# Causal mask of a chunked linear-attention block moved from VectorE to GpSimd, with the sums over W1 dealt out anew between VectorE and ScalarE

## The chip, the cores and the metric

One Trainium2 chip, all 8 cores. Each core runs the same program on one of the 8 sequences of the batch; the weights are given to every core and nothing is exchanged. The metric is the device time of the slowest core in microseconds. A core has five engines: PE (TensorE, the matrix engine), DVE (VectorE), ACT (ScalarE), POOL (GpSimd) and SP, which here only issues transfers.

## The reference

Each core computes one layer: `x + attention(xn) + ffn(xn)`, with x of 2048 x 1024.

```
xn = (x - mean(x)) / sqrt(var(x) + 1e-5)
q, k = xn @ Wq.T, xn @ Wk.T            # 16 heads of 16 features
v = xn @ Wv.T                          # 16 heads of 64
f(t) = [1, t / 2, (t x t) / (4 * sqrt(2))]        # 1 + 16 + 256 features
A = tril(f(q) @ f(k).T)
y = A @ v;  y = y / sqrt(mean(y * y) + 1e-5) * g
attention = y @ Wo.T
W' = clip(round(W / mean(abs(W))), -1, 1)         # for W1 and W2, forward value
ffn = gelu(xn @ W1'.T + b1) @ W2'.T + b2          # inner width 4096
```

The product f(q).f(k) of two tokens is a square of q.k plus constants, so within a chunk of 128 tokens the kernel takes `(SC*q.k + BI)^2`, and adds half of everything (the `tril05` product) for the rest. mean(abs(W1)) needs a pass over the whole of W1 before the first weight can be made ternary.

## The kernel before

**Attention, steps 0 to 31 (`for i in range(NI)` in every stream).** Eight heads are handled in steps 0 to 15, the other eight in steps 16 to 31; a step is one chunk of 128 tokens. In step i PE makes the scores of 8 heads (`scores`, tile pSS or pW, L1063). ACT squares them into `Am` (L921), a tile of 128 x 8 x 128 in bf16 with two buffers. DVE multiplies `Am` by the triangle `tril` in place (L752). PE meanwhile adds the contribution of the earlier chunks (`y_before`, L1076 to L1092), updates the running state (`update`, L1111, L1116) and makes the next step's keys, values and query features (`own`, L976, L988; `spread_q`, L1000). Then `y_within` (L1101) multiplies the masked `Am` with the values; it waits for the mask (dMK). From step 19 on `proj_out(i-3)` follows (L1135, 16 matmuls), which DVE copies out (`empty_wo`, L686). In steps 16 and 17 DVE also scales the output weights (L791). In steps 0 to 9 DVE normalizes the tokens that are still missing (L551, L552, L564). PE, ACT, DVE and SP run their own hand-written lists of instructions in order; a semaphore count joins them. PSUM is shared out in "units": two pairs of banks take turns, and a unit may be filled only when the unit two before it was emptied.

**Queries in block form.** Once in four steps (in steps 2, 5, 9, 13, 17, 21 and 25) PE makes the q and k of the next block B of 512 tokens (L965), DVE empties them to `qkT` (L636), and small transfers copy each of 8 heads into the block-diagonal `qblk` (L361, `q_block`) and 2 larger ones the raw q into `qf1` (L388, `q_raw`, semaphore dQR). PE needs `qblk` at the scores of step 4B and `qf1` at `y_before(4B)` (L1087). For B up to 4, POOL issues 6 of the 8 `qblk` transfers (`q_share`) and SP 2; for B of 5 to 7 SP issues all 8. Behind them on SP stand `q_raw`, the transposes of y (L395) and the writes of `rst` (L402), one after another.

**Loads on POOL.** POOL issues the 1 MB parts of W1 and W2 in the order of `LOADS`, into two buffers `stg` (L534). Each waits until the part two before it is used. Parts a1 0 to 15 are the pass for the mean: DVE sums parts 0 to 5 in steps 10 to 15 (L690) and ACT parts 6 to 15 in steps 16 to 25 (L904), at the end of the step. t1 and t2 are the parts again, made ternary by DVE (L714, L717); the first two t1 parts are done in halves in steps 28 to 31.

**Feed-forward.** From about 305 us on PE does `up` (L1200) and `down` (L1222), 1024 matmuls each, while ACT does the gelu and DVE makes the weights ternary.

The lines that decide the order around the change, for ACT and for PE:

```
            e.wait_ge(pYD, i + 1)
            e.activation(ysq[:], pY[:, 512 * b:512 * b + 512],
                         AF.Square).then_inc(aYS, 1)
            if i in A1_ACT:
                n = len(A1_DVE) + A1_ACT.index(i)
                abs_sum(("a1", n), C_A1 + n, sA1)
```
```
        def y_within(i):
            b = i % 2
            yb = pY[:, 512 * b:512 * b + 512]
            e.wait_ge(dMK, i + 1)
```

Of the kernel before, what the change touches and what calls it, by code (L numbers as in the profile page):

```python
# [168 lines left out]
def build_program():  # L169
# [298 lines left out]
    def gp_stream(e):  # L468
# [26 lines left out]
        for n in range(2):
            slot(n)
            e.dma_start(out=wv[:, 1, 4 * n:4 * n + 4, :],
                        in_=wv_d[1, 4 * n:4 * n + 4].rearrange("k p f -> p k f")
                        ).then_inc(dV1[n], 16)
# [6 lines left out]

        q_block(e, 1, range(2, 8), dQP)
        slot(4)
        wo_in(0)
        q_block(e, 2, range(2, 8), dQP)  # L510
        wo_in(1)
        slot(6)
        wo_in(2)
        slot(7)
        e.dma_start(out=wqk[:, 1, :, :], in_=wqk_d[1]).then_inc(dQK[1], 16)
        slot(8)
        for n, (kind, u) in enumerate(LOADS):
            if (kind, u) in Q_BEFORE:
                q_block(e, Q_BEFORE[(kind, u)], range(2, 8), dQP)
            if (kind, u) == ("a1", 2):  # L520
                slot(10)
                wo_in(3)
                e.dma_start(out=b2bc[:], in_=b2_d.broadcast_to([128, D])).then_inc(dB2, 16)
            before = [m for m in range(n) if STG[m] == STG[n]]
            if before:
                was, wu = LOADS[before[-1]]
                if was == "a1" and wu < len(A1_DVE):
                    e.wait_ge(sA1D, wu + 1)
                elif was == "a1":
                    e.wait_ge(sA1, wu + 1 - len(A1_DVE))  # L530
                else:
# [754 lines left out]
```

## Time and profile before

| | before |
|---|---|
| median of 3 runs (lowest to highest) | 763.61 us (760.34 to 764.1) |
| the profiled execution, slowest core | 763.98 us, span 762.5 us (core 4) |
| spans of the 8 cores | 756.2 to 762.5 us |
| mean granted TensorE clock of the cores | 0.984 to 0.993 |
| attention (to the first `up`) | about 305.6 us |
| PE / DVE / ACT / POOL busy | 689.0 / 423.4 / 252.7 / 61.6 us |

The span runs from the first to the last instruction of a core. The profiled execution was 1.5 us longer than its span, and 0.4 us above the median. Times in the rows are us from the span's start. "L921" is a line of the kernel. A releaser is what ended an engine's wait. PE's matmuls are pipelined, so their starts say more than their ends.

### The profile page before, as it was taken

Reading aid. Unit: us, or ns where it says so; the run is one execution under the profiler, and the core shown is the slowest. Engines: PE = TensorE matmul, PEld = TensorE weight load, DVE = VectorE, ACT = ScalarE, POOL = GpSimd, SP = SyncE. Lnnn points to the kernel's source line nnn. Section 1 sums busy time; section 2 is a strip of 40 time slices with the busy share of each in tenths; the row PEclk is TensorE's granted clock in tenths of the full one; section 3 lists DMA queues with packets and bytes.
Section 4 is the critical chain, followed back from the end, with each engine's and each line's share of the span. In section 5 each row is a group of like instructions: output and inputs, shape, how many; then the busy total and the mean of one; then the engine's idle time right before and its main releaser. Section 6 shows DMA issues by size and latency. Waiting matters only on the chain.

```text
span 762.5 us, 11450 instructions; the slowest of 8 cores (756.2 to 762.5 us)
## 1 busy us (share of the span) xinstructions
PE 689.0 (90%) x3995; PEld 337.4 (44%) x4050; DVE 423.4 (56%) x651; ACT 252.7 (33%) x332; POOL 61.6 (8%) x95
## 2 busy tenths in 40 slices
PE   2777888887788887999999999999999999999998
PEld 1344544544444444444444444444444444444443
DVE  6678665777556565366646536351564555401554
ACT  3456676658767443223232323332100000000000
POOL 3001202121100000000000001100010000000000
PEclk9999999999999999999999999999999999999999
DMA  8875282958759524559776613633354666300674
GB/s 173 193 154 101 62 158 56 211 157 212 171 171 245 183 70 126 142 206 284 240 262 197 219 55 124 207 112 110 111 185 146 190 218 213 97 1 18 206 226 159
DMA packets 65414, 121.49 MB, mean 159 GB/s; under 512 B 22096, under 2 KB 28112, under 8 KB 65360
## 3 DMA queue, kind: packets, MB, share of 16 engines
q1 hardware_dynamic: 46880, 64.52, 28.6%
q0 software_dynamic: 18480, 56.24, 27.0%
q8 instruction: 35, 0.57, 0.3%
q14 instruction: 19, 0.16, 0.1%
HBM read 103.30 MB, written 16.78 MB: 157 GB/s over the span
## 4 chain that ended last, share of the span: by engine, by line
PE 81%; ACT 6%; issue 5%; DVE 3%; DMA 3%; SPq 2%; DVEq 0%; ACTq 0%
PE pST L1200 8%; PE pSS L1200 7%; PE pW L1200 7%; PE pY L1222 7%; PE pST L1222 7%; PE pSS L1222 7%; PE pW L1222 7%; PE pY L1200 7%; PE pSS L976 4%; PE pW L1135 3%; PE pW L976 3%; PE pSS L965 3%; PE pSS L1135 2%; ACT Am L921 2%; PE pW L965 1%
## 5 line engine op out<-in xcount | busy, mean ns | idle before, releaser
L1222 PE MATMUL pW<-w2t,hT 128*128 128x512 bf16 x251 | 65.4, 379 | 0.3
L1222 PE MATMUL pY<-w2t,hT 128*128 128x512 bf16 x250 | 65.2, 379 | 0.4
L1222 PE MATMUL pST<-w2t,hT 128*128 128x512 bf16 x251 | 65.3, 379 | 0.3
L1222 PE MATMUL pSS<-w2t,hT 128*128 128x512 bf16 x251 | 65.3, 379 | 0.3
L1200 PE MATMUL pST<-xnT,w1t 128*128 128x512 bf16 x272 | 61.5, 379 | 0.0
L1200 PE MATMUL pSS<-xnT,w1t 128*128 128x512 bf16 x256 | 57.9, 379 | 0.4 <-DVE consts L700 0.4
L1200 PE MATMUL pW<-xnT,w1t 128*128 128x512 bf16 x256 | 57.9, 379 | 0.0
L1200 PE MATMUL pY<-xnT,w1t 128*128 128x512 bf16 x240 | 54.2, 379 | 0.0
L714 DVE TENSOR_SCALAR w1t<-stg,consts 128x2048 bf16<-128x2048 f32 (+1 forms) x18 | 21.0, 1164 | 52.8 <-PE pY L1200 52.5
L534 POOL DMA_DIRECT2D stg<-w1r x32 | 24.5, 767 | 308.5 <-DVE w1t L717 192.9
L714 DVE TENSOR_SCALAR w2t<-stg,consts 128x2048 bf16<-128x2048 f32 x16 | 20.5, 1283 | 44.5 <-PE pY L1200 26.6
L835 DVE TENSOR_TENSOR res<-res,b2bc 128x512 f32<-128x512 f32 x32 | 22.1, 691 | 40.1 <-DMA res<-res_scr 40.1
L1200 PEld LDWEIGHTS pST<-xnT,w1t 128*128 128x128 bf16 x272 | 26.6, 98 | 32.1
L695 DVE TENSOR_REDUCE consts<-stg 128x1 f32<-128x2048 f32 x16 | 36.0, 2279 | 7.1 <-DMA stg<-w2r 7.1
L717 DVE SCALAR_TENSOR_TENSOR w1t<-stg,consts,w1t 128x2048 bf16<-128x2048 f32 (+1 forms) x18 | 38.1, 2114 | 1.9
L1222 PEld LDWEIGHTS pY<-w2t,hT 128*128 128x128 bf16 x256 | 25.1, 98 | 30.5 <-issue 0.5
L717 DVE SCALAR_TENSOR_TENSOR w2t<-stg,consts,w2t 128x2048 bf16<-128x2048 f32 x16 | 37.6, 2352 | 1.7
L1200 PEld LDWEIGHTS pSS<-xnT,w1t 128*128 128x128 bf16 x256 | 25.0, 98 | 30.5 <-issue 0.5
L1200 PEld LDWEIGHTS pW<-xnT,w1t 128*128 128x128 bf16 x256 | 25.1, 98 | 30.2
L1222 PEld LDWEIGHTS pW<-w2t,hT 128*128 128x128 bf16 x256 | 25.1, 98 | 30.2
L1222 PEld LDWEIGHTS pST<-w2t,hT 128*128 128x128 bf16 x256 | 25.0, 98 | 30.3
L1222 PEld LDWEIGHTS pSS<-w2t,hT 128*128 128x128 bf16 x256 | 25.1, 98 | 30.1
(186 smaller groups left out, 1035.5 us busy)
## 6 DMA issues: line engine op xcount, KB each, us to landing
stg<-w1r POOLq DMA_DIRECT2D x32, 1024.0 KB, 7.1
stg<-w2r SPq DMA_DIRECT2D x16, 1024.0 KB, 8.8
stg<-w2r POOLq DMA_DIRECT2D x16, 1024.0 KB, 6.4
xr<-x SPq DMA_DIRECT2D x16, 512.0 KB, 5.6
res_scr<-rst SPq DMA_DIRECT2D x16, 512.0 KB, 3.6
res<-res_scr SPq DMA_DIRECT2D x32, 256.0 KB, 4.2
xs<-x SPq DMA_DIRECT2D x32, 256.0 KB, 4.3
out<-osb SPq DMA_DIRECT2D x32, 256.0 KB, 2.8
```

The costliest lines, as they stand in the source:

```text
L534: e.dma_start(out=stg[:, STG[n], :].rearrange("p (m f) -> p m f", m=4, f=512), in_=src.rearrange("m p f -> p m f")).then_inc(dL[STG[n]], 16)
L695: e.tensor_reduce(cc(C_A2 + n), stg2[:, n % 2, :], AX, ALU.add, apply_absolute_value=True).then_inc(sA2, 1)
L714: e.tensor_single_scalar(dst, src, cc(col + 1), ALU.is_lt).then_inc(sTA, 1)
L717: last = e.scalar_tensor_tensor(dst, src, cc(col), dst, ALU.is_gt, ALU.subtract)
L835: e.tensor_tensor(res[:, n % 2, :], res[:, n % 2, :], b2bc[:, dh * 512:dh * 512 + 512], ALU.add).then_inc(dRB, 1)
L921: e.activation(Am[:, b, :, :].rearrange("p h f -> p (h f)"), banks(("s", i)), AF.Square, bias=cc(C_BI), scale=SC).then_inc(aW, 1)
L965: mm = e.matmul(dst, wqk[:, hf, kd, o:o + 128], xnT[:, t0:t0 + 4, kd, :], start=(kd == 0), stop=(kd == KD - 1))
L976: mm = e.matmul(dst, xnT[:, c, kd, :], wv[:, hf, kd, :], start=(kd == 0), stop=(kd == KD - 1))
L1135: mm = e.matmul(bank(key, dh), yT[:, c, k, :], wo[:, k, 512 * dh:512 * dh + 512], start=(k == 0), stop=(k == KD - 1))
L1200: mm = e.matmul(ps[:, 512 * half:512 * half + 512], w1t[:, j % 6, kd, :], xnT[:, 4 * tb:4 * tb + 4, kd, :], start=(kd == 0), stop=(kd == K ...
L1222: return e.matmul(out_bank(n), hT[:, j, 128 * t:128 * t + 128], w2t[8 * dh + j // 4][:, j % 4, :], start=(j == 0), stop=(j == NJ - 1))
```

## The change

DVE no longer multiplies by the triangle. POOL does an index select on `Am` in place (`affine_select`: element j of partition p is kept where j - p >= 0, else 0) in each of the 32 steps, and the `tril` tile goes. POOL's list is written out by steps: first the select of step i, then what it issues in step i. Of the 8 `qblk` transfers of a block SP now issues 4 and POOL 4, for all seven blocks; POOL issues its four behind the select of the step after `qk`. The sums of W1 stay in steps 10 to 25, but of parts 6 to 15 every second one (6, 8, 10, 12, 14, in steps 16, 18, 20, 22, 24) goes from ACT to DVE. The loads for them are issued at fixed steps: 0 and 1 in step 8, part n in step 9 + n.

```diff
-Q_BEFORE = {("a1", 1): 3, ("a1", 5): 4}
+GP_Q = {3: 1, 6: 2, 10: 3, 14: 4, 18: 5, 22: 6, 26: 7}
+GP_LOADS = {8: [0, 1], 25: [16], 26: [17], 30: [18]}
+for _n in range(2, 16):
+    GP_LOADS[9 + _n] = GP_LOADS.get(9 + _n, []) + [_n]
...
-A1_DVE = list(range(10, 16))
-A1_ACT = list(range(16, 26))
+A1_SLOT = list(range(10, 26))
+A1_DVE = list(range(6)) + list(range(6, 16, 2))
+A1_ACT = list(range(7, 16, 2))
...
-    def q_share(B):
-
-        return 6 if B <= 4 else 0
+    Q_SHARE = 4
...
-                q_block(e, i // 4 + 1, range(8 - q_share(i // 4 + 1)), dQS)
+                q_block(e, i // 4 + 1, range(8 - Q_SHARE), dQS)
...
+        def load(n):
+            kind, u = LOADS[n]
             before = [m for m in range(n) if STG[m] == STG[n]]
             if before:
                 was, wu = LOADS[before[-1]]
-                if was == "a1" and wu < len(A1_DVE):
-                    e.wait_ge(sA1D, wu + 1)
+                if was == "a1" and wu in A1_DVE:
+                    e.wait_ge(sA1D, A1_DVE.index(wu) + 1)
                 elif was == "a1":
-                    e.wait_ge(sA1, wu + 1 - len(A1_DVE))
+                    e.wait_ge(sA1, A1_ACT.index(wu) + 1)
...
+        for i in range(NI):
+
+            am = Am[:, i % 2, :, :]
+            unit_emptied(e, ("s", i))
+            e.affine_select(am, am, [[0, 8], [1, 128]], ALU.is_ge, 0.0, base=0,
+                            channel_multiplier=-1).then_inc(gMK, 1)
...
+            if i in GP_Q:
+                q_block(e, GP_Q[i], range(8 - Q_SHARE, 8), dQP)
...
+            for n in GP_LOADS.get(i, []):
+                load(n)
+        for n in range(19, len(LOADS)):
+            load(n)
...
-            unit_emptied(e, ("s", i))
-            e.tensor_tensor(Am[:, b, :, :], Am[:, b, :, :],
-                            tril[:].unsqueeze(1).broadcast_to([128, 8, 128]),
-                            ALU.mult).then_inc(dMK, 1)
...
-            if i in A1_DVE:
-                n = A1_DVE.index(i)
+            if i in A1_SLOT and A1_SLOT.index(i) in A1_DVE:
+                n = A1_SLOT.index(i)
                 abs_sum(("a1", n), C_A1 + n)
...
-            if i in A1_ACT:
-                n = len(A1_DVE) + A1_ACT.index(i)
+            if i in A1_SLOT and A1_SLOT.index(i) in A1_ACT:
+                n = A1_SLOT.index(i)
                 abs_sum(("a1", n), C_A1 + n, sA1)
...
-            e.wait_ge(dMK, i + 1)
+            e.wait_ge(gMK, i + 1)
```

**ACT, from the square of y of step 18 to the scores' square of step 19.** Before (L904 is the sum over a part of W1, L889 and L890 are the squares of the raw q):

```order
L944 ACTIVATE ysq<-pY 128x512
L904 ACTIVATE stg,consts<-stg 128x2048
L889 ACTIVATE qf_88<-pSS 32x512
L890 ACTIVATE qf_88<-pSS 32x512
L921 ACTIVATE Am<-pW,consts 128x1024
```

And in the changed kernel, whose lines are numbered one higher there:

```order
L945 ACTIVATE ysq<-pY 128x512
L890 ACTIVATE qf_88<-pSS 32x512
L891 ACTIVATE qf_88<-pSS 32x512
L922 ACTIVATE Am<-pW,consts 128x1024
```

The sum is gone from between them; the same holds between steps 16 and 17, where L944, L904 and L921 stood in a row.

**SP, from the last transposes before block 6 to the writes behind it (steps 19 to 22).** Before:

```order
L402 DMA res_scr<-rst 128x1024
L395 DMA_TRANSPOSE yT<-ytm 128x4x128
L361 DMA qblk<-qkT 16x512 x8
L388 DMA qf_88<-qkT 64x512 x2
L402 DMA res_scr<-rst 128x1024
L395 DMA_TRANSPOSE yT<-ytm 128x4x128
```

Now:

```order
L408 DMA res_scr<-rst 128x1024
L401 DMA_TRANSPOSE yT<-ytm 128x4x128
L367 DMA qblk<-qkT 16x512 x4
L394 DMA qf_88<-qkT 64x512 x2
L408 DMA res_scr<-rst 128x1024
L401 DMA_TRANSPOSE yT<-ytm 128x4x128
```

Half of the small transfers stand in front of `q_raw` and of the write of `rst`; the order is else the same.

**POOL, steps 17 to 20, in the changed kernel** (before, these were only the rows of stg, one behind another):

```order
L524 AFFINE_SELECT Am<-Am 128x1024
L517 DMA stg<-w1r 128x4x512
L524 AFFINE_SELECT Am<-Am 128x1024
L367 DMA qblk<-qkT 16x512 x4
L517 DMA stg<-w1r 128x4x512
L524 AFFINE_SELECT Am<-Am 128x1024
L517 DMA stg<-w1r 128x4x512
```

Each load, with the wait for its buffer, now stands between two selects, and the four transfers of `qblk` stand behind the select of step 18.

## Rows read from the trace of the kernel before

**Rows 1.** Page, part 1: busy us, share of the span, instructions

```profile
PE 689.0 (90%) x3995; PEld 337.4 (44%) x4050; DVE 423.4 (56%) x651; ACT 252.7 (33%) x332; POOL 61.6 (8%) x95
```

**Rows 2.** Waits of PE, 164 to 303 us: engine line, waited for, us, times, longest

```profile
PE pY L1101 <- DVE Am L752: 5.6, 3, 3.1
PE pW L1000 <- ACT Am L921: 4.2, 3, 2.4
```

**Rows 3.** Timeline of ACT, squares of steps 15, 26 and 28: start us, us

```profile
165.34 1.12 ACT L921 ACTIVATE Am<-pW,consts 128x1024 bf16<-128x1024 f32 x1
...
252.71 1.11 ACT L921 ACTIVATE Am<-pSS,consts 128x1024 bf16<-128x1024 f32 x1 [4.17 <-PE pSS L1063]
...
269.91 1.11 ACT L921 ACTIVATE Am<-pSS,consts 128x1024 bf16<-128x1024 f32 x1 [2.59 <-PE pSS L1063]
```

**Rows 4.** Timeline of PE, `y_within` of steps 15, 26 and 28

```profile
167.40 0.39 PE L1101 MATMUL pY<-vk,Am 128*128 128x64 bf16 x8 [1.32 <-DVE Am L752]
...
254.76 0.39 PE L1101 MATMUL pY<-v,Am 128*128 128x64 bf16 x8
...
273.64 0.40 PE L1101 MATMUL pY<-vk,Am 128*128 128x64 bf16 x8
```

**Rows 5.** Timeline of DVE, mask of step 26

```profile
253.92 0.69 DVE L752 TENSOR_TENSOR Am<-Am,tril 128x1024 bf16<-128x1024 bf16 x1 [0.34 <-ACT Am L921]
```

**Rows 6.** Groups of POOL by shape: count, busy us, mean ns, idle before

```profile
L361 POOL DMA_DIRECT2D qblk<-qkT x24 | 11.6, 494 | 66.3 <-DVE qkT L636 66.3
...
L481 POOL MEMSET qf<- 128x2048 bf16 x1 | 1.8, 1808 | 0.0
```

**Rows 7.** Timeline of ACT, steps 16 to 19

```profile
175.42 1.94 ACT L904 ACTIVATE stg<-stg 128x2048 f32<-128x2048 f32 x1
...
177.31 1.14 ACT L921 ACTIVATE Am<-pW,consts 128x1024 bf16<-128x1024 f32 x1
...
189.24 1.90 ACT L904 ACTIVATE stg<-stg 128x2048 f32<-128x2048 f32 x1
...
192.32 1.11 ACT L921 ACTIVATE Am<-pW,consts 128x1024 bf16<-128x1024 f32 x1
```

**Rows 8.** Timeline of DVE: a sum over W1, emptying of block 5, mask of step 18

```profile
169.62 2.28 DVE L690 TENSOR_REDUCE consts<-stg 128x1 f32<-128x2048 f32 x1
...
184.70 1.23 DVE L636 CAST qkT<-pSS 128x1024 bf16<-128x1024 f32 x1 [2.41 <-PE pSS L965]
...
187.42 0.69 DVE L752 TENSOR_TENSOR Am<-Am,tril 128x1024 bf16<-128x1024 bf16 x1
```

**Rows 9.** Timeline of PE, steps 20 and 24

```profile
201.48 0.38 PE L1087 MATMUL pY<-st,qf 128*128 128x256 bf16 x2 [2.44 <-DMA qf<-qkT]
...
236.96 0.38 PE L988 MATMUL pSS<-KX,qkT 128*128 128x512 bf16 x1 [1.50 <-DVE rst L686]
```

**Rows 10.** Timeline of SP's queue, blocks 5 and 6

```profile
186.00 5.93 SPq L361 DMA_DIRECT2D qblk<-qkT  x8
192.04 1.17 SPq L388 DMA_DIRECT2D qf<-qkT  x2
...
227.68 0.99 SPq L402 DMA_DIRECT2D res_scr<-rst  x1
```

**Rows 11.** Timeline of DVE, step 24, and second half of a ternary part, step 30

```profile
235.48 1.22 DVE L686 COPY rst<-pSS 128x1024 f32<-128x1024 f32 x1 [2.98 <-DMA res_scr<-rst]
...
298.04 1.28 DVE L717 SCALAR_TENSOR_TENSOR w1t<-stg,consts,w1t 128x1024 bf16<-128x1024 f32 x1
```

**Rows 12.** Timelines of ACT and PE, step 31

```profile
296.40 1.11 ACT L921 ACTIVATE Am<-pSS,consts 128x1024 bf16<-128x1024 f32 x1 [2.59 <-PE pSS L1063]
...
300.07 0.39 PE L1101 MATMUL pY<-vk,Am 128*128 128x64 bf16 x8 [3.10 <-DVE Am L752]
```

**Rows 13.** Critical chain of 0 to 340 us, a piece of step 2: start us, us

```profile
44.18 0.68 DVE consts L551
```

**Rows 14.** Busy time by stretch: us, PE, PEld, DVE, ACT, POOL busy, granted clock

```profile
198.90:209.10 10.20, 7.63 (x57) 4.46 (x58) 5.18 (x12) 5.70 (x9) 1.04 (x2) 0.83 0.96 196
```

More of the change, by code:

```diff
@@ L95, in square_unit @@
     return ("qv" if 2 <= B <= 4 else "qg", B)
-N_FIRST = 18
-N_SETUP = 27
+N_FIRST = 17
+N_SETUP = 26
 def unit_table():
@@ L149 @@
 ORD = [STG[:n + 1].count(STG[n]) for n in range(len(LOADS))]
-Q_BEFORE = {("a1", 1): 3, ("a1", 5): 4}
+GP_Q = {3: 1, 6: 2, 10: 3, 14: 4, 18: 5, 22: 6, 26: 7}
+GP_LOADS = {8: [0, 1], 25: [16], 26: [17], 30: [18]}
+for _n in range(2, 16):
+    GP_LOADS[9 + _n] = GP_LOADS.get(9 + _n, []) + [_n]
+GP_LOADS[25] = [16]
+GP_LOADS[26] = [17]
 T_PE = 4
-A1_DVE = list(range(10, 16))
-A1_ACT = list(range(16, 26))
+A1_SLOT = list(range(10, 26))
+A1_DVE = list(range(6)) + list(range(6, 16, 2))
+A1_ACT = list(range(7, 16, 2))
 def updates(i):
@@ L234, in build_program @@
     KX = at("KX", [128, 8, 64], BF16, 196.5)
-    tril = at("tril", [128, 128], BF16, 197.5)
     tril05 = at("tril05", [128, 128], BF16, 197.75)
@@ L302, in build_program @@
     dL = [S("dL0"), S("dL1")]
-    sIO = S("sIO"); sMS = S("sMS"); sSU = S("sSU")
+    sIO = S("sIO"); gMK = S("gMK"); sMS = S("sMS"); sSU = S("sSU")
     sLB = S("sLB"); sLA = S("sLA"); sLS = S("sLS"); sLR = S("sLR"); sXN = S("sXN")
@@ L312, in build_program @@
     sA1 = S("sA1"); sA1D = S("sA1D"); sA2 = S("sA2"); aG = S("aG")
-    dQM = S("dQM"); dMK = S("dMK"); dW = S("dW"); dKF = S("dKF"); dRD = S("dRD"); dRC = S("dRC")
+    dQM = S("dQM"); dW = S("dW"); dKF = S("dKF"); dRD = S("dRD"); dRC = S("dRC")
     dNM = S("dNM"); dS1 = S("dS1"); sTR = S("sTR"); sTH = S("sTH"); sTC = S("sTC")
@@ L491, in gp_stream @@
                         ).then_inc(dV0[n], 16)
-        def slot(i):
-            e.wait_ge(dMK, i + 1)
[L495 to L499, printed above, removed]
         def wo_in(n):
@@ L505, in wo_in @@
             ).then_inc(dWO, 16)
[L507 to L523, printed above, removed]
+        def load(n):
+            kind, u = LOADS[n]
             before = [m for m in range(n) if STG[m] == STG[n]]
@@ L535, in gp_stream @@
                         in_=src.rearrange("m p f -> p m f")).then_inc(dL[STG[n]], 16)
+        for i in range(NI):
[3 more added lines that the diff above has]
+                            channel_multiplier=-1).then_inc(gMK, 1)
+            if i < 2:
+                e.dma_start(out=wv[:, 1, 4 * i:4 * i + 4, :],
+                            in_=wv_d[1, 4 * i:4 * i + 4].rearrange("k p f -> p k f")
+                            ).then_inc(dV1[i], 16)
+            if i in GP_Q:
+                q_block(e, GP_Q[i], range(8 - Q_SHARE, 8), dQP)
+            if i in (4, 5, 6, 10):
+                wo_in({4: 0, 5: 1, 6: 2, 10: 3}[i])
+            if i == 7:
+                e.dma_start(out=wqk[:, 1, :, :], in_=wqk_d[1]).then_inc(dQK[1], 16)
+            if i == 10:
+                e.dma_start(out=b2bc[:], in_=b2_d.broadcast_to([128, D])).then_inc(dB2, 16)
+            for n in GP_LOADS.get(i, []):
+                load(n)
+        for n in range(19, len(LOADS)):
+            load(n)
     def vec_stream(e):
@@ L579, in vec_stream @@
         pub(e.tensor_single_scalar(htmp[:], hio[:], 0.0, ALU.is_ge))
-        pub(e.tensor_single_scalar(tril[:], t2, 0.0, ALU.is_ge))
         fence()
@@ L1056, in scores @@
                 else:
-                    shares = [q_share(n) for n in range(1, B + 1)]
-                    e.wait_ge(dQS, 16 * (8 * B - sum(shares)))
-                    if shares[-1]:
-                        e.wait_ge(dQP, 16 * sum(shares))
+                    e.wait_ge(dQS, 16 * (8 - Q_SHARE) * B)
+                    e.wait_ge(dQP, 16 * Q_SHARE * B)
                 k_ready(e, B)
@@ L1098, in y_within @@
             yb = pY[:, 512 * b:512 * b + 512]
-            e.wait_ge(dMK, i + 1)
+            e.wait_ge(gMK, i + 1)
             for h in range(8):
```

## The prediction

> **What bounds the kernel now.** I read the page first. PE is busy for 689.0 of 762.5 us and DVE for 56% [rows 1], and the feed-forward has next to no idle time of PE, so whatever the change does happens before about 305 us. There I took the waits of PE, then the timelines of the four engines side by side. Two waits name the path that is touched: `y_within` on the mask (5.6 us in 3 pieces) and the query features on ACT's square (4.2 us) [rows 2].
>
> The wait list hides most of it. From the start of ACT's square to the start of `y_within` it is 2.06 us in step 15 and 2.05 us in step 26 [rows 3, 4]. I find the same 2.05 to 2.06 in eight steps: 15, 16, 19, 21, 22, 23, 25 and 26, and 2.20 in step 17. It is a sum: mask starts 1.21 behind the square (253.92 - 252.71), takes 0.69, and PE follows 0.15 later [rows 3, 4, 5]. So in these eight steps the mask's length is on the path one for one, although nothing is booked as a wait: the eight feature matmuls between are released by the same square and end at the same time. In step 28 the distance is 3.73 (269.91 to 273.64) [rows 3, 4], because the values' projection lies between; there 1.7 us are free. Steps 3 to 14 have 3.4 to 4.4 us, so 1.4 us or more.
>
> **The price of the select, T.** No row of before shows a POOL instruction that reads SBUF. Bounds: a memset of 128x2048 takes 1808 ns [rows 6]; half of it, for 1024 elements, is 0.90 us, and a select can't be much under what only writes. If reading, comparing and writing each went at that pace it would be 2.7 us. The memset is the nearest row, same engine and same bytes written; I take a third more for the read and the compare, **T = 1.2 us**, and keep 0.9 and 2.7. `y_within` is then ready 2.56 us behind the square, 0.51 later than now.
> A rule speaks against the move. The Trainium skill (GPSIMD Engine Reference, section 3.1) has this engine at about 1.8 cycles of 1.2 GHz per element in a tight loop and 2.6 with two inputs, and section 4.1 leaves elementwise work to VectorE. My estimates by that page are 1.5 and 2.2 us plus a start; the sum below would come to about 761 and 770 instead of 758. No run here shows it.
>
> **Steps 15 to 19.** Removed: ACT's sums in steps 16 and 18. Before, the square of step 17 started at 177.31 behind a sum that began at 175.42, and that of step 19 at 192.32 [rows 7]. Without the sum each starts 1.9 us earlier, as its scores and y squares were there: gain 3.8. Step 18: the mask waited for DVE, which was emptying block 5 from 184.70 on and then scaled the output weights until 187.42 [rows 8]. POOL isn't in that queue: square at 185.12, select at 186.33 + 1.2 = 187.5 against 188.11, gain 0.6. Added: 0.51 in steps 15, 16 and 19, 0.36 in step 17, together -1.9. PE is 2.5 us ahead when step 19 ends. DVE's 2.28 us sums [rows 8] in steps 16 and 18 replace the mask's 0.69. In step 16 this makes DVE late: 2.28 + 1.7 for the weights in front of step 17's work puts the emptying of block 5 where it was (my count: 0.1 to 0.2 later), which keeps the keys of step 19 back; the second gain, behind ACT, is not touched. That is in the 2.5.
>
> **Step 20.** Here PE waited 2.44 us for the raw q of block 5 [rows 9]. SP issued 8 small transfers from 186.00 in 5.93 us and only then, at 192.04, the two raw ones [rows 10]. With 4 of them it gets there 3.4 us earlier (one of the last four took 1.5). They lay beside a 1 MB load of POOL and took 8.5 us against a median of 2.3; I leave them that slow, since POOL now issues its four (494 ns each, [rows 6]), then the load, at about the same time. PE could gain 2.5 + 2.44 = 4.9, the transfer allows 3.4. **Through step 20: -3.4.** What is lost by T in steps 15 to 19 is covered up to 1.5 us by this.
>
> **Steps 21 to 26.** Steps 21, 22, 23, 25, 26: +0.51 each, +2.6. The sums taken from ACT in steps 20, 22 and 24 were hidden there (ACT waited for PE behind them); on DVE they stand behind the copy of `rst` and end before the next step's state product is wanted, by 1 us or more, so nothing. Step 24: the copy of `rst` stood until 235.48 for the write before it, which SP issued at 227.68 behind the eight transfers of block 6 [rows 10, 11]. It is issued 2.5 us or more earlier now, so the 1.50 us wait of PE [rows 9] goes, and next comes the select itself at 2.56 instead of 3.55: -1.5 with the ACT copy behind it. POOL's transfers for `qblk` are wanted a step and a half later and hide.
>
> **Steps 27 to 31.** 27 to 30: zero, cover 1.7 us at T = 1.2 by 1.2 (gone beyond T = 2.4). Step 31: the mask stood behind DVE's ternary half, which ran from 298.04 on, and PE waited 3.10 us [rows 11, 12]. POOL would start at 296.40 + 1.21 = 297.6 and release PE at 298.95 instead of 300.07: -1.1.
>
> **Steps 0 to 10.** DVE's chain (statistics, then normalizing) is on the path in steps 1 and 2 [rows 13]; two masks of 0.6 us (start to start) leave it: -1.2. For block 1, SP issues 4 small transfers instead of 2 and POOL starts behind a select; both land about when they did, with PE then busy or waiting for ACT: zero, at most +0.5. The loads 0 and 1 both go in step 8, earlier than now; later ones wait for a sum that ended before their step's select. Where such a wait were late it would hold the next select; I find none, since the sum of step i ends before the square of step i + 1 does, or within 1 us.
>
> **Clock.** In 198.9 to 209.1 the granted clock was 0.83, behind the wait of step 20, so part of the stretch ran at 1.2 GHz instead of 2.4 [rows 14]; 0.17 of 10.2 us is 1.7. I count half of it back: -0.9.
>
> **Sum.** -3.4 + 2.6 - 1.5 - 1.1 - 1.2 - 0.9 = **-5.5 us**. The profiled execution took 763.98 (span 762.5), 0.4 over the median of 763.6; against the median this gives **758 us**. The feed-forward is PE's own, so it carries over whole. About 0.5% (3.8 us) is what a measurement of this kernel can tell from no change.
>
> **Rivals.**
> 1. *The select is long.* With T beyond 1.5 the cover of step 20 is used up, and eight steps plus 24 and 31 pay. At T = 1.7: 2.4 gained through step 20, 5.05 lost in 21 to 26, 1.0, 0.6, 1.2 and 0.5 gained elsewhere: about 763, no change. At T = 2.3: steps 15 to 19 turn from +2.5 to -3.0, `y_within` of step 20 is 2 late, 8.0 more in 21 to 26, small gains left of 0.5: **about 772**, slower. It decides from T = 2.0 on. For: POOL's rows are all writes, three operations per element may not fit in one pass. Against: iotas and memsets here run at 0.9 ns per element.
> 2. *The two engines get into each other's way.* In steps 29 to 31 the select starts while DVE makes ternary halves of 0.7 and 1.3 us (298.04, [rows 11]). If one has to wait for the other, the select of step 31 ends no earlier than the mask did (1.1 lost), and steps 29 and 30 pay about 0.5 each; with it, some of the 1.2 of the early steps: **about 761**. The Trainium skill (SBUF — State Buffer, section Who interferes with whom) says just this: the port pair shared by the two is an exclusive lock, taken for a whole instruction, against DVE instructions with two SBUF inputs or in a two-port mode. In steps 15 to 26 DVE then works on PSUM tiles and one-input sums, where the rule sees no conflict.
> 3. *The gains are absorbed.* DVE's extra sums delay the state product or emptying of block 5 by more than I count, or the raw q lands as late as before: 2 to 3.4 of the gain go, **about 761**.
> 4. *More is gained.* T near 0.9 (-1.5 to -2), the raw q lands in 2.3 us (-1.5), the clock stays up (-0.8): **about 754**.
>
> **How the numbers follow.** Forecast (756 to 760) 0.36; rival 4 0.15; rivals 2 and 3 together 0.17, a third of it still beyond the 0.5% bound; rival 1 with T from 1.4 to 2.0 0.14, with T over 2.0 0.18. The forecast's upper edge, 759.8 to 760, is a loss of a few hundredths. Faster: 0.15 + 0.33 + 0.06 = 0.54. Slower: 0.18. Same: the rest, 0.28. The range goes from 752 to 768: below are the best cases together, above it the T over 2.1.
>
> **What would show it.** Right: selects of 1.0 to 1.4 us; `y_within` 2.4 to 2.7 behind the square in the eight steps; squares of steps 17 and 19 directly behind ACT's small work; the wait for the raw q under 2 us; no `rst` wait in step 24; attention ending 4 to 7 us earlier. Wrong: selects over 2 us, or of changing length beside DVE's L645 to L663 and L717, waits of POOL for a sum in front of a select, the raw q still 8 us behind block 5's emptying, or PE waiting for the state product (L765) in steps 17, 21, 23 or 25.

## The result, and the profile after

The changed kernel took 760.97 us (median of 14 runs, 758.37 to 762.8) against 763.21 us for the kernel before (14 runs, 759.1 to 764.92) on the same chip. The ratio is 0.9971, 95% interval 0.9957 to 0.9984: 2.2 us faster, less than half of the 5.5 us forecast, and inside the bound of 0.5% that was set for "no change".

| | before | after |
|---|---|---|
| profiled execution: span of the slowest core | 762.5 us (core 4) | 759.2 us (core 5) |
| spans of the 8 cores | 756.2 to 762.5 us | 753.8 to 759.2 us |
| step 15 to step 31, median of cores | 128.8 us | 126.2 us |
| step 15 to step 31, highest core | 131.1 us | 130.6 us |

The last two rows are from the start of ACT's square of `Am` of step 15 to that of step 31, the stretch on which most of the forecast rests. Four cores gained 3.6 to 4.9 us there (0, 2, 4 and 6, which had waited for the raw q before), cores 3 and 7 gained 0.9 and 0.6, and cores 1 and 5 lost 3.4 and 2.7. So the highest value hardly moved, and the metric is the slowest core.

In the two profiled executions the slowest core nevertheless gained 3.3 us. Core 5 after, against core 4 before: 0.4 us later at the square of step 0, 0.4 less to step 15, 0.5 less from step 15 to 31, and 2.9 less from the square of step 31 to the end. Of these 2.9, 1.05 is the select of step 31. Some 1.5 are the 16 matmuls behind it, on core 4 before, core 5 after and core 0 after (the first row shows 15 of them):

```profile
300.64 5.08 PE L1135 MATMUL pW<-wo_sb,yT 128*128 128x512 bf16 x15 [0.18 <-issue]
```
```profile
298.95 3.61 PE L1134 MATMUL pW<-wo_sb,yT 128*128 128x512 bf16 x16
```
```profile
294.43 5.30 PE L1134 MATMUL pW<-wo_sb,yT 128*128 128x512 bf16 x16
```

The granted clock in 300 to 310 us was 0.83 on core 4 before and 1.00 on core 5 after. Core 0 of the changed kernel waited the same 2.06 us in front of these matmuls as core 5, and there they are slow. So this part can't be credited to the change.

The page of the changed kernel, busy time and the group of the select (as [rows 1], and the new work on POOL):

```profile
PE 691.8 (91%) x4050; PEld 335.8 (44%) x4050; DVE 417.8 (55%) x623; ACT 243.4 (32%) x322; POOL 99.1 (13%) x131
...
L524 POOL TENSOR_SCALAR_AFFINE_SELECT Am<-Am 128x1024 bf16<-128x1024 bf16 x32 | 35.3, 1104 | 208.4 <-ACT Am L922 208.4
```

A select takes 1.10 us on average, close to the 1.2 us of the prediction. The waits of PE and ACT in 24 to 303 us, core 5 (what waited, for what, us in total, times, longest):

```profile
PE pY L1100 <- POOL Am L524: 9.4, 13, 2.1
...
ACT stg L905 <- DMA stg<-w1r: 7.5, 3, 4.2
```

The first looks worse than [rows 2], but much of it is the 0.43 us by which the select is longer, which in many steps now shows as a wait, where the feature matmuls covered all of the mask before. The second is new: ACT, which has one sum over a part of W1 every second step, now waits for the part to arrive. The three engines around steps 17 to 20 on core 5, timeline (start us, us, operation, idle before and what ended it); ACT first:

```profile
182.43 1.91 ACT L905 ACTIVATE stg<-stg 128x2048 f32<-128x2048 f32 x1 [2.38 <-DMA stg<-w1r]
184.25 0.18 ACT L905 ACTIVATION_READ_ACCUMULATOR stg<-stg 128x1 f32 x1
184.34 1.09 ACT L922 ACTIVATE Am<-pW,consts 128x1024 bf16<-128x1024 f32 x1
...
189.32 1.11 ACT L922 ACTIVATE Am<-pW,consts 128x1024 bf16<-128x1024 f32 x1
...
197.72 1.91 ACT L905 ACTIVATE stg<-stg 128x2048 f32<-128x2048 f32 x1 [4.24 <-DMA stg<-w1r]
199.53 0.19 ACT L905 ACTIVATION_READ_ACCUMULATOR stg<-stg 128x1 f32 x1
199.63 1.09 ACT L922 ACTIVATE Am<-pW,consts 128x1024 bf16<-128x1024 f32 x1
```

POOL:

```profile
173.67 1.09 POOL L524 TENSOR_SCALAR_AFFINE_SELECT Am<-Am 128x1024 bf16<-128x1024 bf16 x1 [5.20 <-ACT Am L922]
174.71 0.76 POOL L517 DMA_DIRECT2D stg<-w1r  x1
...
185.56 1.21 POOL L524 TENSOR_SCALAR_AFFINE_SELECT Am<-Am 128x1024 bf16<-128x1024 bf16 x1 [4.92 <-ACT Am L922]
186.73 1.98 POOL L367 DMA_DIRECT2D qblk<-qkT  x4
188.70 0.80 POOL L517 DMA_DIRECT2D stg<-w1r  x1
```

PE:

```profile
195.59 0.59 PE L1062 MATMUL pW<-qblk,qkT 128*128 128x512 bf16 x2
...
200.97 0.61 PE L1001 MATMUL pW<-qkT,L 128*128 128x128 bf16 x8 [3.26 <-ACT Am L922]
```

Read from the end. PE waits 3.26 us for the square of step 20. Its scores were there at 196.2 (195.59 + 0.59), but ACT stands at the sum of part 9, the last thing it does in step 19, and that part lands only at 197.7. POOL issued its load at 188.70: behind the select of step 18, which itself waits for ACT's square, and behind four small transfers. Its buffer had been free since ACT's sum of part 7 ended at 184.34; before the change the load went out right behind that sum. The 1 MB then takes 8.9 us. Part 7 (load at 174.71, sum at 182.43) is the same on a smaller scale. A late part costs differently from core to core: ACT waits 1.8 to 4.2 us for part 9, and the interval from the square of step 19 to that of step 20 is 7.4 to 10.3 us, against 6.6 before. On the two cores where PE's wait behind it was longest (2.48 us on core 1, 3.26 on core 5) the next 16 matmuls are slow as well, core 5:

```profile
202.42 5.30 PE L1134 MATMUL pSS<-wo_sb,yT 128*128 128x512 bf16 x16
```

The granted clock is 0.83 there in 200 to 210 us, and interval 20 is 8.6 us on these two cores against 6.95 on the other six.

What came as forecast: PE's wait for the raw q of block 5 [rows 9] is gone on all cores (the interval from the square of step 20 to that of 21 has a median of 6.95, before it was 9.9 to 10.2 on cores 0, 2, 4 and 6), that for `rst` in step 24 [rows 11] too, and step 31 is 1.05 us shorter: square at 295.97, `y_within` 2.62 behind it, against 3.67 in [rows 12].

```profile
298.59 0.39 PE L1100 MATMUL pY<-vk,Am 128*128 128x64 bf16 x8 [2.06 <-POOL Am L524]
```

Steps 0 to 14 took what they took before (137.5 us from square 0 to square 15, before 137.6). One of these intervals has to be known for what follows. Interval 2, from the square of step 2 to that of step 3, takes 12.5 us on some cores and 13.8 to 15.4 on others, often in the same execution. In it PE waits 2.3 us for ACT, the same on every core, and then makes the q and k of block 1 with 16 matmuls. Core 2 and core 0 of the changed kernel:

```profile
51.17 3.61 PE L966 MATMUL pSS<-xnT,wqk_sb 128*128 128x512 bf16 x16 [2.27 <-ACT xnT L873]
```
```profile
51.90 5.30 PE L966 MATMUL pSS<-xnT,wqk_sb 128*128 128x512 bf16 x16 [2.28 <-ACT xnT L873]
```

The granted clock in 45 to 55 us is 1.00 on core 2 and 0.86 on core 0. Before, none of the eight cores had the short form, after the change three did, and five in e1_loads_first. Differences of 1 to 3 us between single cores or executions can come from here alone.

### The profile page after: what moved, and what is told of

Same layout as the page of the kernel before. It is cut to its first block, busy times and chain, and to the rows that moved or that the text cites. A ratio compares the mean times of both kernels' runs of the same rounds, so it can differ in the third digit from the quotient of the medians.

```text
span 759.2 us, 11498 instructions; the slowest of 8 cores (753.8 to 759.2 us)
## 1 busy us (share of the span) xinstructions
PE 691.8 (91%) x4050; PEld 335.8 (44%) x4050; DVE 417.8 (55%) x623; ACT 243.4 (32%) x322; POOL 99.1 (13%) x131
## 4 chain that ended last, share of the span: by engine, by line
PE 81%; ACT 6%; DMA 5%; issue 4%; DVE 2%; POOL 2%; SPq 0%; ACTq 0%; DVEq 0%; POOLq 0%
PE pST L1199 8%; PE pY L1221 7%; PE pSS L1199 7%; PE pST L1221 7%; PE pW L1199 7%; PE pW L1221 7%; PE pSS L1221 7%; PE pY L1199 7%; PE pSS L977 4%; PE pW L1134 4%; PE pW L977 4%; PE pSS L1134 3%; ACT Am L922 3%; DMA xr<-x 2%; PE pSS L966 2%
## 5 line engine op out<-in xcount | busy, mean ns | idle before, releaser
L524 POOL TENSOR_SCALAR_AFFINE_SELECT Am<-Am 128x1024 bf16<-128x1024 bf16 x32 | 35.3, 1104 | 208.4 <-ACT Am L922 208.4
L722 DVE SCALAR_TENSOR_TENSOR w1t<-stg,consts,w1t 128x2048 bf16<-128x2048 f32 (+1 forms) x18 | 39.9, 2219 | 1.9
```

The source lines that it names most:

```text
L524: e.affine_select(am, am, [[0, 8], [1, 128]], ALU.is_ge, 0.0, base=0, channel_multiplier=-1).then_inc(gMK, 1)
L722: last = e.scalar_tensor_tensor(dst, src, cc(col), dst, ALU.is_gt, ALU.subtract)
```

## The experiments

Each kernel is the changed one with one edit, or several where told. "Distance" is from ACT's square to `y_within`, "interval i" from the square of step i to that of step i + 1, both medians of the 8 cores of a profiled execution unless said otherwise. The kernel before ran beside each; ratios are to it.

**e1_loads_first.** The loads of the parts that ACT sums are issued in front of the select of their step, not behind it.

```diff
+GP_EARLY = {9 + _n: _n for _n in (7, 9, 11, 13, 15)}
+for _i in GP_EARLY:
+    GP_LOADS[_i] = [m for m in GP_LOADS[_i] if m != GP_EARLY[_i]]
...
+            if i in GP_EARLY:
+                load(GP_EARLY[i])
             unit_emptied(e, ("s", i))
```

> The changed kernel, but the loads of W1 parts 7, 9, 11, 13 and 15 stand in front of their step's select on POOL instead of behind it (and behind the four qblk transfers in steps 18 and 22). Theory L (late parts: ACT stands 2.4 and 4.2 us for parts 7 and 9 in the profiled core, and the squares of steps 18 and 20 stand behind those sums): these loads go out 2.8 and some 4 us earlier, ACT's waits for them fall under 0.5 us, the interval of the squares of steps 19 to 20 falls from a median of 8.0 us to 6.6 to 7.1 and that of the worst core from 10.3 to about 7; time 2 to 3.5 us below the changed kernel: 757.5 to 759, ratio to the kernel before 0.992 to 0.995. Rival D (DVE's extra sums and the weights' scaling bound steps 16 to 20): intervals and time stay, ratio 0.997. Rival C (the loads are slow because of what lies beside them, not because of their place): ACT waits as long as now, ratio 0.996 to 0.998.

Measured: 759.65 us, ratio 0.9938 (0.9918 to 0.9957). Interval 19 is 6.97 (6.96 to 7.17 over the cores; 7.43 to 10.31 in the changed kernel), interval 20 6.96 to 7.00, and step 15 to 31 125.3 to 125.7 us on every core. ACT on core 5:

```profile
178.41 1.91 ACT L910 ACTIVATE stg<-stg 128x2048 f32<-128x2048 f32 x1 [0.26 <-DMA stg<-w1r]
...
190.95 1.94 ACT L910 ACTIVATE stg<-stg 128x2048 f32<-128x2048 f32 x1
```

The second sum finds its part there (4.24 us of wait before), the first waits 0.26. The place of five loads in POOL's list is all that differs, so the late loads are the cause of what was missing in steps 17 to 20. It is 4.7 us under before by ratio, near the sum that was forecast. Against the changed kernel that is 2.5 us, with intervals of the ratios that just touch (0.9957), while on the slowest core of the stretch the traces say 4.8 us (130.6 to 125.7). The slowest core is now another one, core 7, and what it lost was lost in interval 2: 15.3 us against 12.5 on five others.

**e2_sums_back.** The sums of parts 6 to 15 all on ACT again.

```diff
-A1_DVE = list(range(6)) + list(range(6, 16, 2))
-A1_ACT = list(range(7, 16, 2))
+A1_DVE = list(range(6))
+A1_ACT = list(range(6, 16))
```

> The changed kernel, but ACT sums all parts 6 to 15 again, DVE only 0 to 5. If taking the sums from ACT in steps 16 and 18 was worth what the squares' intervals say (16 to 17: 5.43 to 3.54, 18 to 19: 7.2 to 6.0), they go back to 5.4 and 7.2 and the time rises; but with slower steps the late parts 7 and 9 come in time again. Theory L: of the 3.1 us, 1.5 to 2.5 were given back at the late parts, so this version is only 0.5 to 1.5 us slower than the changed kernel, ratio 0.998 to 1.000, intervals 17 to 18 and 19 to 20 back at 7.3 and 6.9 or less. Rival D: the whole 3 us or more are lost, ratio 1.001 or more.

Measured: 762.86 us, ratio 0.9981 (0.9965 to 0.9996). Interval 16 is 5.43 again (3.54 in the change): the sum in front of the square of step 17 costs its 1.9 us one for one. Interval 18 is 6.96 against 6.01, and interval 19 7.04. Interval 20 stays at 6.96 and 24 without the `rst` wait. So of the two sums in which the prediction saw a gain, the first is worth 1.9 us and the second about 1. The rest of the second goes to a new wait, which is in the changed kernel and in e1_loads_first, and neither before nor here: in step 18 DVE, which did a sum and the output weights before, is late in emptying block 5. Changed kernel, core 5, PE:

```profile
185.30 0.38 PE L989 MATMUL pSS<-KX,qkT 128*128 128x512 bf16 x1 [1.10 <-DVE qkT L641]
```


**e3_select_twice.** Every select is done two times, the second behind the first.

```diff
             e.affine_select(am, am, [[0, 8], [1, 128]], ALU.is_ge, 0.0, base=0,
-                            channel_multiplier=-1).then_inc(gMK, 1)
+                            channel_multiplier=-1).then_inc(gM0, 1)
+            e.wait_ge(gM0, i + 1)
+            e.affine_select(am, am, [[0, 8], [1, 128]], ALU.is_ge, 0.0, base=0,
+                            channel_multiplier=-1).then_inc(gMK, 1)
```

> The changed kernel with every select done twice, the second waiting for the first. The sum of the prediction says that the select's length is on the path one for one in the eight steps with only the feature matmuls in between (15, 16, 19, 21, 22, 23, 25, 26), and now also in 17, 18, 20, 24 and 31, which read 2.5 to 2.7 us: 1.09 to 1.2 us more in each, so +13 times 1.15 = 15 us, ratio 1.014 to 1.018; in steps 28 to 30 the distance goes from 3.73 to at most 3.8. If only the booked waits counted (9.4 us in 13 waits) the same steps pay, so this prices the slope; a ratio under 1.008 would say that the steps take it up elsewhere.

Measured: 784.88 us, ratio 1.0257 (1.0224 to 1.029), by the ratios 22 us more than the change, where 15 were expected. The distance is 3.70 in most of steps 15 to 26 (3.90 in 15, 3.84 in 18), 1.22 more, one for one as the prediction had it. In 29, 30 and 31 it is 4.65, more than expected in each of them. And the steps lose more than the distance: intervals 21 and 22 have medians of 13.27 and 11.57 us against 10.41 and 8.67, so 2.9 us each for 1.22 of select. Not on all cores, though: on cores 3 and 4 they are 11.64 and 9.89, which is 1.22 more and nothing else. Step 21, `y_within` and the 16 matmuls behind it, core 1 and then core 4:

```profile
217.06 0.43 PE L1103 MATMUL pY<-v,Am 128*128 128x64 bf16 x8 [1.73 <-POOL Am L527]
217.49 5.18 PE L1137 MATMUL pSS<-wo_sb,yT 128*128 128x512 bf16 x16
```
```profile
215.63 0.39 PE L1103 MATMUL pY<-v,Am 128*128 128x64 bf16 x8 [1.73 <-POOL Am L527]
215.97 3.61 PE L1137 MATMUL pSS<-wo_sb,yT 128*128 128x512 bf16 x16
```

Busy time and granted clock of interval 21 on core 1 and on core 4 (us from:to, length, PE, PEld, DVE, ACT, POOL busy, granted clock, DMA share, GB/s):

```profile
213.36:226.65 13.29, 11.52 (x74) 5.43 (x73) 7.57 (x13) 5.79 (x8) 2.94 (x3) 0.87 0.41 130
```
```profile
211.93:223.57 11.64, 9.87 (x74) 5.08 (x73) 7.58 (x13) 5.79 (x9) 2.94 (x3) 1.00 0.50 154
```

Same kernel, same execution, same wait of 1.73 us: where the granted clock stayed at 1.00 the step costs 1.22 more, and where part of it ran at 1.2 instead of 2.4 GHz some 1.7 us come on top. In the changed kernel the granted clock of core 5 is 1.00 in 210 to 303. So the clock is what makes 2.9 out of 1.22.

**e4_half.** In steps 15, 16 and 19 to 26 DVE multiplies heads 0 to 3 and POOL selects heads 4 to 7; `tril` is built again.

```diff
+    def mask_dve(i):
+        return 4 if i in (15, 16) or 19 <= i <= 26 else 0
...
+            if k < 8:
+                e.affine_select(am[:, k:8, :], am[:, k:8, :], [[0, 8 - k], [1, 128]],
+                                ALU.is_ge, 0.0, base=0,
+                                channel_multiplier=-1).then_inc(gMK, 1)
...
+            if k:
+                unit_emptied(e, ("s", i))
+                e.tensor_tensor(Am[:, b, 0:k, :], Am[:, b, 0:k, :],
+                                tril[:].unsqueeze(1).broadcast_to([128, k, 128]),
+                                ALU.mult).then_inc(dMK, 1)
```

> The changed kernel, but in steps 15, 16 and 19 to 26 DVE masks the first four heads by multiplication (about 0.4 us) and POOL selects the other four (0.55 to 0.6 us). If the select's length is the price, y_within stands 2.0 to 2.1 us behind the square in these ten steps instead of 2.48, gain 0.4 us in each: 3.5 to 4 us less steps that wait for the late parts anyway (19, 20), so 2.5 to 4 us below the changed kernel, ratio 0.992 to 0.994. Rival: the two engines' accesses exclude one another (DVE multiply with two inputs in SBUF beside a select): then the two halves come one behind the other, distance 2.3 to 2.5, ratio 0.996 to 0.998.

Measured: 762.93 us, ratio 0.9992 (0.9973 to 1.0012): the gain of the change is gone. That is neither what was expected (0.992 to 0.994) nor its rival (0.996 to 0.998). Most of these steps have a distance of 2.39 (2.48 in the change), but 19, 21 and 25 have 3.2 to 3.5. Core 1, step 21, DVE and then PE:

```profile
205.35 2.28 DVE L703 TENSOR_REDUCE consts<-stg 128x1 f32<-128x2048 f32 x1
207.54 0.42 DVE L767 TENSOR_TENSOR Am<-Am,tril 128x512 bf16<-128x512 bf16 x1
```
```profile
208.10 0.39 PE L1117 MATMUL pY<-v,Am 128*128 128x64 bf16 x8 [1.50 <-DVE Am L767]
```

DVE's half stands behind its own sum of part 10; POOL's half had been done at 206.5. That is what the whole select buys: it isn't in DVE's line. The second thing shows where both halves start together, in step 23 (DVE, then POOL):

```profile
225.88 0.89 DVE L767 TENSOR_TENSOR Am<-Am,tril 128x512 bf16<-128x512 bf16 x1
```
```profile
225.87 0.62 POOL L530 TENSOR_SCALAR_AFFINE_SELECT Am<-Am 128x512 bf16<-128x512 bf16 x1 [4.96 <-ACT Am L936]
```

The same multiply takes 0.42 us by itself and 0.89 here. It ends 0.28 us behind the select (226.77 against 226.49), so most of the time beside the select was lost to it. Halving the work between these two engines saves 0.09 to 0.17 us of distance where both are free.

**e5_mask_dve.** e1_loads_first, and DVE multiplies in all steps (`mask_dve` returns 8).

> This is e1_loads_first (loads of parts 7, 9, 11, 13, 15 ahead) with the triangle multiplied by DVE again in every step; the deal of the sums, the q transfers and the loads stay. It prices the move of the mask by itself. Theory (select costs 0.43 us in each step whose distance from ACT's square to y_within is free of cover, and relieves only steps in which DVE is late): distance back to 2.05 in steps 15, 16, 20, 22, 24, 26 (0.43 gained each, 2.6 together); but the masks of steps 17, 19, 21, 23 and 25 now stand behind DVE's 2.28 us sums (and the rst copy in 19 to 25): there 3.3 to 3.7 us instead of 2.48, about 1 us lost each (4 to 5), step 18 0.4 to 0.6 lost, step 31 1.05 lost. Sum 3 to 4 us slower than e1_loads_first, 763 us. Rival (the move of the mask is of no use anywhere, its price of 0.43 is all there is): 2 to 3 us faster than e1_loads_first, 757 us. Second rival (DVE's freed time in steps 0 to 9 was worth something): intervals 0 to 9 longer by over 0.5 us together.

Measured: 768.83 us, ratio 1.0058 (1.0035 to 1.0081), some 9 us slower than e1_loads_first, more than twice what was expected. The second rival is settled only in part. On the cores where the clock stayed up in interval 2, intervals 0 to 9 sum to 94.4 to 94.6 us with either engine doing the mask (cores 0 and 7 here, five cores of e1_loads_first), and interval 1 is 6.75 everywhere, so DVE's freed time as such buys nothing. The medians are 95.8 here and 94.5 there, over the rival's 0.5, and that difference is nearly all in interval 2. Whether the mask's place changes how often the clock falls there, one execution of each doesn't show. Distances are 2.05 in steps 15, 16, 20, 22, 24 and 26 and 3.65 to 3.81 in 19, 21 and 25, as expected; step 23 keeps 2.10. Two things were missed. Step 17 has 6.06: on DVE its mask stands behind the sum of part 6 and the scaling of the output weights. Core 2, DVE and then PE:

```profile
177.03 2.28 DVE L708 TENSOR_REDUCE consts<-stg 128x1 f32<-128x2048 f32 x1
179.23 1.79 DVE L811 TENSOR_SCALAR wo_sb<-wo_sb,consts 128x1024 bf16<-128x1024 bf16 x4
180.94 0.67 DVE L772 TENSOR_TENSOR Am<-Am,tril 128x1024 bf16<-128x1024 bf16 x1
```
```profile
181.76 0.51 PE L1122 MATMUL pY<-v,Am 128*128 128x64 bf16 x8 [3.82 <-DVE Am L772]
182.31 5.07 PE L985 MATMUL pSS<-xnT,wqk_sb 128*128 128x512 bf16 x16
...
211.71 0.39 PE L1122 MATMUL pY<-v,Am 128*128 128x64 bf16 x8 [1.77 <-DVE Am L772]
212.04 5.30 PE L1156 MATMUL pSS<-wo_sb,yT 128*128 128x512 bf16 x16
```

And behind such a wait the 16 matmuls that follow take 5.07 and 5.30 us, where 16 such matmuls take 3.61 at full clock (core 5 of the changed kernel above); the granted clock is 0.86 in 175.70 to 187.91 and 0.87 in 207.97 to 221.33. So DVE can take the sums only because the mask left it. What the mask's move is worth with the sums left on ACT was not measured.

**e6_q_back.** e1_loads_first with the small q transfers as before the change (`q_share`: POOL 6 of 8 up to block 4, then none).

> This is e1_loads_first with the small q transfers issued as before the change (POOL 6 of 8 for blocks 1 to 4, SP all 8 for blocks 5 to 7). It prices the deal of the transfers. Theory (the 4:4 deal gets the two raw q transfers of block 5 away 3.4 us earlier and frees the write that the copy of rst of step 24 waits for): the interval of step 20 goes from 6.96 to 8.5 to 10 us on four of the cores and that of step 24 from 6.96 to 7.7 or more with a distance of 2.85 or more; 1.5 to 4 us slower than e1_loads_first, 761 to 763 us; steps 21 to 23 and 25 as there. Rival (PE arrives so much later in step 20 that the transfer would be in time anyhow, and the gain of step 20 came from elsewhere): intervals 20 and 24 stay at 6.96 and the time within 0.5 us of e1_loads_first.

Measured: 758.76 us, ratio 0.9932 (0.9906 to 0.9957), the same as e1_loads_first. The rival's numbers came: interval 20 is 6.96 to 7.0 on seven cores and 7.86 on one, interval 24 6.96 on all. Core 5 pays elsewhere, a wait of 1.7 us for `qblk` in front of step 20's scores. So SP's eight transfers alone were not the cause of the raw q's delay. SP and POOL on core 4, here:

```profile
183.95 4.98 SPq L371 DMA_DIRECT2D qblk<-qkT  x8
```
```profile
191.67 0.76 POOL L521 DMA_DIRECT2D stg<-w1r  x1 [1.19 <-DVE consts L701]
```

and POOL on core 4 of the kernel before, the row that I did not set beside [rows 10]:

```profile
183.76 0.75 POOL L534 DMA_DIRECT2D stg<-w1r  x1 [5.01 <-ACT stg L904]
191.78 0.75 POOL L534 DMA_DIRECT2D stg<-w1r  x1 [7.27 <-ACT stg L904]
```

Before, the raw q of core 4 went out at 192.04 [rows 10], 0.26 us behind a 1 MB load, and its two transfers took 6.5 and 8.5 us to land. Here it goes out at 189.04, 2.6 us ahead of the load, and lands in 2.1 and 2.6. Over all cores the order goes with the landing, but loosely. Before, the load was 0.15 to 0.33 us ahead on cores 0, 1, 2, 4 and 6, and the later of the two transfers took 6.3 us on core 1 and 8.2 to 8.5 on the four others. On cores 3, 5 and 7 the load came 0.06 to 0.5 us behind, and it took 6.1 to 6.5. PE waited on the four cores with 8.2 us and more, and not on core 1. Here all loads come 2.3 us or more behind, and the later landing is 2.5 to 3.5 us on six cores, 5.2 on core 7 and 6.9 on core 5. So a load just ahead goes with a late landing, but there is another cause that these rows don't name.

In e2_sums_back the sums' deal was as before and the transfers were dealt 4:4; here it is the other way round, and neither has the wait. So neither of the two is needed for it where the other is there. Both kernels share the loads' fixed places between the selects, which would do as a cause as well, and the mask moved alone, without either, was not measured.

**e7_by_step.** What was found, put together: loads first; DVE multiplies in steps 15, 16 and 20 to 26, POOL selects in all others; DVE sums only parts 6 and 8 of the later ones.

```diff
+GP_EARLY = {9 + _n: _n for _n in (7, 9, 11, 12, 13, 14, 15)}
...
+A1_DVE = [0, 1, 2, 3, 4, 5, 6, 8]
+A1_ACT = [7, 9, 10, 11, 12, 13, 14, 15]
...
+    def mask_dve(i):
+        return 8 if i in (15, 16) or 20 <= i <= 26 else 0
```

> A version put together from what was found. The change with the triangle dealt by steps: DVE multiplies in steps 15, 16 and 20 to 26, where it is free in time, POOL selects in the other steps (0 to 14, where there is cover, 17 to 19 and 27 to 31, where DVE is late). DVE sums only parts 0 to 5, 6 and 8; ACT sums 7 and 9 to 15, as in steps 20, 22 and 24 ACT's sums lie beside PE's work. Loads of parts 7, 9 and 11 to 15 go ahead of the step's mask. Theory: distance 2.05 in steps 15, 16, 20 to 26, 2.5 to 2.8 in steps 17 to 19, 2.6 in step 31; against e1_loads_first 0.43 gained in each of the nine steps, 3.9 us: 756 us, ratio 0.989. Rival 1 (the sums given back to ACT in steps 20, 22, 24 delay the square of the next step): intervals 20, 22 and 24 longer than 6.53, 8.34 and 6.53; each 0.5 to 1.9 us, 757 to 760 us. Rival 2 (the rst wait of step 24 comes back): distance of 2.85 or more there, 757 us.

Measured: 757.17 us, ratio 0.9901 (0.9871 to 0.9931). Distances 2.05 in the nine steps, 2.5 in 17 and 19, 3.23 in 18, 2.62 in 31; intervals 20 to 26 6.61, 10.12, 8.39, 6.57, 6.71, 10.13, 8.69. Step 15 to 31 takes 123.2 us against 125.6 in e1_loads_first and 126.2 in the change. Rival 2 is not there, and of rival 1 a trace: intervals 20, 22 and 24 are 0.1, 0.05 and 0.2 us over its bounds. The spans are 748.9 to 753.8 us; the granted clock is 1.00 from 172 to 260 us on core 4. It is faster than the kernel before beyond doubt, and than the changed one (the intervals of the ratios do not meet); against e1_loads_first the intervals of the ratios overlap, and there it is the traces of one execution each that say 2.4 us.

## Why the prediction was wrong

By its own steps, after against before in medians of the cores unless a core is named:

| step of the prediction | forecast | measured |
|---|---|---|
| T, the select | 1.2 us | 1.09 in most, 1.21 to 1.24 beside DVE in steps 18 (core 5) and 29 to 31 |
| distance in the eight steps | 2.56 | 2.48 (+0.43, not +0.51) |
| steps 15 to 19 | -2.5 | -1.9; +0.6 on core 5 against before's core 4 |
| same, loads in front (e1) | | -2.7 |
| step 20 with the clock | -0.9 and -0.9 | -3.2 against core 4; -1.5 on core 5 |
| steps 21 to 26, extra T | +2.6 | +1.65: 1.04 in 21 to 23, 0.61 in 25 and 26 |
| step 24 | -1.5 | -0.8 (-1.8 in the highest core) |
| step 31 | -1.1 | -1.05 |
| steps 1 and 2 | -1.2 | 0 where the clock is the same |
| from the square of step 31 to the end | as before | 463.2 to 465.9 us over the cores, before 464.5 to 467.3 |

The last row answers "it carries over whole": the feed-forward is PE's own, but the matmuls in front of it are slow on some cores and fast on others, in either kernel.

**The step that failed** is the one on the loads: "later ones wait for a sum that ended before their step's select. Where such a wait were late it would hold the next select; I find none". That asked whether a load holds the select. The other direction was not asked: whether the select holds the load. A part's buffer was free well before, but POOL's list has the select first, the select waits for ACT's square, and in step 18 four transfers of 2 us together stand in between as well; then come up to 8.9 us of landing. Before, the load of part 9 went out at 183.76 on core 4, while step 17 ran; after, on core 5, at 188.70, near the end of step 18. On cores 1 and 5 PE's wait behind it was followed by slow matmuls, 1.7 us more. Putting the load first gave 2.5 us by the ratios (0.9971 to 0.9938), three quarters of the 3.3 us between forecast and result, and ended the spread between the cores in steps 15 to 31.

**The second gain of steps 15 to 19 was mis-sized.** The prediction had DVE's emptying of block 5 0.1 to 0.2 us later and the square of step 19 1.9 us earlier, "the second gain, behind ACT, is not touched". Interval 18 went from 7.20 to 6.01 us, 1.2 instead of 1.9, and PE waits 1.10 us for that emptying where it did not wait before. In e1_loads_first the sum of steps 15 to 19 came out at the forecast (-2.7) with this term off, so other terms of it were off the other way.

**The saved mask of steps 1 and 2 was worth nothing.** The critical chain went through DVE's statistics [rows 13], but behind them stands PE's update. In the changed kernel DVE waits there in step 1, where it had no time to wait before:

```profile
41.14 0.69 DVE L766 TENSOR_TENSOR st<-pST,m 128x512 bf16<-128x512 f32 x1 [0.92 <-PE pST L1115]
```

A row of a chain says who ended last, not by how much; the 1.2 us should have been bounded by what is late next. Interval 1 is 6.75 us before and after and in e5_mask_dve.

**Right in the result, not in the cause: step 20.** The prediction gave the 4:4 deal 3.4 us, SP reaching the raw q sooner. It does, but e6_q_back gives the deal back and the wait does not return. "I leave them that slow" was the wrong reading of the 8.5 us: in the changed kernel, where the raw q goes out 0.2 to 1.5 us ahead of the load, the later transfer lands in 2.1 to 5.8. That the term came true, and by more than was forecast, is luck in part. Also missed: [rows 9] are core 4's, and only four of eight cores had that wait (interval 20 is 6.6 us on the others). That did not matter for the slowest core, since it was one of the four.

**Which case it was.** The outcome (761) is the number of rival 3, gains absorbed, but mostly not its mechanism: DVE's extra sum did delay the emptying of block 5, by more than was counted, but e1_loads_first keeps that delay and has the gain, and the raw q landed in time. Rival 1 did not happen (T was 1.09), though e3_select_twice shows that its price had been put too low: 772 was the forecast for T = 2.3, 785 was measured with the distance that T = 2.3 gives, because on most cores the clock falls behind the longer waits.

**The engines in each other's way (rival 2)** happens, at small prices. In step 18 of the changed kernel the four scalings of the output weights take 2.52 us where they took 1.66 without a select beside them (e5_mask_dve, core 2), and 1.22 instead of 0.81 us went into DVE's normalizing beside the select of step 0:

```profile
184.96 2.52 DVE L792 TENSOR_SCALAR wo_sb<-wo_sb,consts 128x1024 bf16<-128x1024 bf16 x4
```
```profile
29.53 1.22 DVE L570 TENSOR_SCALAR xn_tm<-xr,consts 128x1024 bf16<-128x1024 f32 x1
```
```profile
188.63 1.66 DVE L811 TENSOR_SCALAR wo_sb<-wo_sb,consts 128x1024 bf16<-128x1024 bf16 x4
```

In step 31 DVE's ternary half took 1.92 us (1.28 in [rows 11]) and the select 1.23; the select of step 31 still came 1.05 us ahead of the old mask, where rival 2 had it no earlier. The 2.28 us sums beside a select cost neither of them anything (e4_half: sum 2.28, half a select 0.63). With the rule of the Trainium skill (SBUF — State Buffer, Who interferes with whom), an exclusive lock on a shared port pair, these traces agree on who is slowed: the multiply of two SBUF tiles, the ternary half with two of them and the scalings of one are, and the one-input sum is not. They do not show the whole price of a lock: the multiply of 0.42 us ended 0.28 us behind the select. The prediction's "in steps 15 to 26 [...] the rule sees no conflict" overlooked the scalings of step 18.

The rule of the Trainium skill on the pace of elementwise work (GPSIMD Engine Reference, section 3.1) was weighed as 1.5 and 2.2 us. The measured 1.09 us for 1024 elements per partition lies under both; T came out nearer to half the memset of [rows 6], 0.90 us, than to either of these figures. The third that the prediction put on top of it was a guess that turned out close.

## What to carry to other kernels

When an engine's list also issues loads, a compute instruction put in front of one ties the load to that instruction's own wait: ask both whether the load holds the compute and whether the compute holds the load, and put the load first where its buffer is free earlier. Move work to a slower engine only in the steps where the faster one is late; here the select loses 0.43 us wherever DVE was free, and gains where DVE had a sum or weights in front; dealing it by steps gave the lowest time. Where a wait of PE comes or goes, read the granted clock and the matmuls behind it too, and read one execution's profile on all cores before a difference of 1 to 3 us is credited to a change. A gain that depends on a small transfer should be tested against the order of the big ones beside it, and on all cores, since the slowest decides.

## What was not expected of the hardware

- Two raw q transfers of 64 KB landed in 2.1 and 2.6 us when issued 2.6 us ahead of a 1 MB load and in 6.5 and 8.5 us when issued 0.26 us behind one (core 4); on core 5 it took 6.9 us with the load 2.65 us behind.
- The same wait of PE of 2.3 us in step 2 was followed by 16 matmuls in 3.61 us on some cores and in 5.1 to 6.5 on others of the same execution (e1_loads_first: five cores and three). In the changed kernel the granted clock around it was 1.00 on core 2 and 0.86 on core 0. In e3_select_twice a wait of 1.73 us did so too, and 1.22 us more of select cost 1.22 us on some cores and 2.9 on others.
- A bf16 multiply of 128x512 took 0.89 us instead of 0.42 when POOL's select of 0.62 us started 0.01 us ahead of it.
